# One kernel, the pieces of neighbouring batches at other steps: where three engines meet in a batch

## The chip, the cores and the metric

The kernel runs on one core of one Trainium2 chip. The time is that of the device for one execution, in microseconds (us). Before the change the median of 3 runs is 987.08 us (986.96 to 987.7).

Engines are named as in the profile: PE is TensorE's matmul, PEld its weight load, DVE is VectorE, ACT is ScalarE, POOL is GpSimd, SP is SyncE, which issues most DMAs.

## The reference

One transformer layer over 16 batches of 512 tokens of 128 numbers, 16 heads of 8, and a feed-forward part with one shared expert and 32 routed ones, each token going to one of them:

```python
mod = (_silu(L0_c) @ L0_wmod).reshape(L0_c.shape[0], 6, 1, -1)      # sa, ca, ga, sb, cb, gb
h = _layernorm(x, axis=-1) * (1 + ca) + sa
x = x + ga * _L0_attn_ref(h, ...)          # q, k rms-normed per head, softmax(q k^T) v, then @ Wo.T
h = _layernorm(x, axis=-1) * (1 + cb) + sb
x = x + gb * _L0_ffn_ref(h, ...)
# in _L0_ffn_ref:
shared_out = _swiglu(x, shared_gate_w, shared_up_w, shared_down_w)
topk_ids, topk_val = jnp.argmax(x @ gate_w, axis=-1), jnp.max(x @ gate_w, axis=-1)
order = jnp.argsort(topk_ids)
sorted_x = (x * jax.nn.sigmoid(topk_val)[:, None])[order]
# ragged gate, up and down matmuls by expert over sorted_x, then back to the old order: routed_out
return shared_out + routed_out
```

## The kernel before

The 16 batches are gone through one after the other, and each engine's program for them is written out in full: `attend(b, ...)` of each engine is called for b = 0 to 15. Every engine works through its own list in order and waits at semaphores for the others, so the place of a piece in the list of its engine is all that sets when it can run.

The attention of a batch takes 32 steps s on TensorE. Step s computes the scores of two heads against 128 keys (`scores`, L1220, into one of two buffers sc) and, at odd s, the values of four heads for the two steps whose exponentials are done (`values`, L1231, into one of two buffers pv, one for a group of four heads). ScalarE makes one exponential of 1024 columns for each step (`exps`, L551). Scores s may not begin before exponential s - 2 has ended, since the two share a buffer. After the 8 steps of a group ScalarE copies pv out (`evacuate`, L575), TensorE transposes the copy back into pv (`transpose_o`, L1239) and VectorE divides by the sum (`normalise`, L789 and L791); only then may the group after next use that pv.

Between these steps stand the pieces of two other batches. Of the batch after (nxt): the transposes of its normed input (`a_transpose_h`, L1156), its copy hT on VectorE (L704), four projections to q, k and v (`a_project`, L1165), each squared by ScalarE (L556) and copied by VectorE (`a_copy_qkv`, L709 and L711), the root of the mean squares (`a_sum_squares`, L715, and `a_inverse_rms`, twelve small operations from L721 on), `a_normed` (L740), the stack of high and low halves (`a_stack_queries` L746, `a_stack_keys` L563 on ScalarE, `a_stack_low` L755), its four transposes (`a_transpose_stack`, L1181) and their copies (`a_copy_stack`, L762). All four projections use the one bank ps_a, each after VectorE's copy of the one before. Of the batch before (prev): the last group's division, the transposes of its output (L1247) and the copy (L798), the output projection (`c_project`, L1253), residual and layer norm (`c_residual`, `c_center` L821, `c_modulate` L830), transposes and their copy tT (L1259, L569), the router (`c_logit` L1265, `c_route` on VectorE from L838 on), the ranks of the tokens within their experts (`c_count`, L1275 to L1278, `c_find_place` from L858 on), the shared expert in four steps (`c_ffn_step` L1292 and L1293, `c_ffn_tanh` L584, `c_ffn_act` L878 and L881, all through ps_a, so one step after the other), its last matmuls (`c_downs`, L1300) and `c_shared` (L886). GpSimd makes the roots of the variances, writes rows scaled by the sigmoid (L480) and scatters them to their experts' places in HBM (L488).

The tables FFN_SLOTS, STACK_SLOTS, LOGIT_SLOTS, PROJECT_SLOTS and KEYS_SLOTS, and numbers in the `attend` functions, say at which step s a piece stands on TensorE and ScalarE. On VectorE the order of the calls in its `attend` is the order of the work. Batch 0 has no prev, batch 15 no nxt. After batch 15 its own pieces are finished alone, a table of the experts' tiles is made, and the tiles of 128 rows go through the routed experts.

Of the kernel before, what the change touches and what calls it, by code (L numbers as in the profile page):

```python
# [35 lines left out]
T = N // 128  # L36
# [49 lines left out]
def layer(nc, x, Wq, Wk, Wv, Wo, qn_w, kn_w, gate_w, sg_w, su_w, sd_w, rg_w, ru_w, rd_w, c, wmod, out):  # L86
    ctx = ExitStack()
    with ctx:
# [179 lines left out]
        FFN_SLOTS = (18, 20, 22, 24)  # L268
        STACK_SLOTS = (26, 27, 28, 29)
        LOGIT_SLOTS = (17, 18)  # L270
        PROJECT_SLOTS = (2, 4, 6, 9)
        KEYS_SLOTS = (20, 22)
# [153 lines left out]
        def _(pool):  # L426
# [56 lines left out]
            def c_scatter(b):  # L483
# [52 lines left out]
        def _(act):  # L536
# [53 lines left out]
            def attend(b, p, later, first):  # L590
                for s in range(PAIRS):
                    exps(b, s)
                    if s in (10, 18, 26):
                        evacuate(b, (s - 10) // 8)
# [6 lines left out]
                    if not first:  # L601
                        prev = b.plus(-1)
                        if s == 15:
                            c_copy_hT(prev)
                        if s == 2:
# [3 lines left out]
                        if s == 21:  # L609
# [44 lines left out]
        def _(dve):  # L654
# [229 lines left out]
            def c_shared(b):  # L884
                dve.wait_ge(c_down, b.at(1, 1))
# [70 lines left out]
            def attend(b, p, later, first):  # L956
                nxt, prev, q = b.plus(1), b.plus(-1), 1 - p
                if later:
                    a_copy_hT(nxt)
                    a_copy_qkv(nxt, q, 0)  # L960
                if not first:
                    normalise(prev, G - 1)
                if later:
                    a_copy_qkv(nxt, q, 1)
                    a_copy_qkv(nxt, q, 2)
                if not first:
                    c_copy_oT(prev)
                if not first:
                    c_residual(prev)
                    c_center(prev)  # L970
                if later:
                    a_copy_qkv(nxt, q, 3)
                if not first:
                    c_modulate(prev)
                normalise(b, 0)
                if later:
                    a_sum_squares(nxt)
                    a_inverse_rms(nxt)
                    a_normed(nxt)
                if not first:  # L980
                    c_ffn_act(prev, 0)
                    c_route(prev)
                if later:
                    a_stack_queries(nxt)
                if not first:
                    c_ffn_act(prev, 1)
                    c_find_place(prev)
                normalise(b, 1)
                if not first:
# [7 lines left out]
                if first:  # L997
                    dve.wait_ge(x_rest, 16)
                if later > 1:
                    a_statistics(b.plus(2))  # L1000
                if later:
                    a_copy_stack(nxt, q, 1)
                if not first:
# [3 lines left out]
                if later > 1:  # L1007
                    a_center(b.plus(2))
                if later:
                    a_copy_stack(nxt, q, 3)  # L1010
                normalise(b, 2)
                if later > 1:
                    a_modulate(b.plus(2))
                if later:
                    slow_shift(nxt, q)

# [110 lines left out]
        def _(pe):  # L1127
# [141 lines left out]
            def c_count(b):  # L1269
# [3 lines left out]
                for t in range(T):  # L1273
# [194 lines left out]
```

## Time and profile before

| | |
|---|---|
| median of 3 runs | 987.08 us |
| profiled execution | 988.72 us, span 986.9 us |
| PE busy | 865.6 us, 88% of the span |
| ACT busy | 663.0 us, 67% |
| DVE busy | 657.2 us, 67% |
| POOL busy | 271.0 us, 27% |
| mean granted clock of TensorE | 0.956 |

The profiled execution's time lies 1.6 us over the median; its span, from the first instruction to the last, 0.2 us under it. The chain of work that ended last lies on PE for 60% of the span, on DVE for 16%, on ACT for 9%; L1231 (values) has 16% of it and L1220 (scores) 9%. Busy shares are means over stages with different limits, so the section on rows looks at one batch, which repeats fourteen times.

A bar of a matmul ends when its results have left the array; the next can start before. So how long a matmul holds the engine is read from start to start.

### The profile page before, as it was taken

How to read it: one execution, taken by the hardware profiler on the slowest of the kernel's cores; microseconds unless marked ns; L12 is line 12 of the kernel's file. 1: busy time of each engine (PE TensorE's matmuls, PEld its weight loads, DVE VectorE, ACT ScalarE, POOL GpSimd, SP SyncE). 2: the span in 40 equal slices, each digit the busy share in tenths (PEclk: the TensorE clock that was granted, in tenths of full speed). 3: DMA queues.
4: the chain of work that ended last, by engine and by line, in shares of the span. 5: the costliest groups of instructions: out<-in, count | busy, mean ns of one | idle time of the engine just before them, and what ended most of it. 6: DMA issues, size and time to landing. Idle time of an engine off the chain costs nothing.

```text
span 986.9 us, 19692 instructions
## 1 busy us (share of the span) xinstructions
PE 865.6 (88%) x5894; PEld 391.7 (40%) x5895; DVE 657.2 (67%) x2196; ACT 663.0 (67%) x1044; POOL 271.0 (27%) x306
## 2 busy tenths in 40 slices
PE   3789999999999999999999999999999666999993
PEld 1223434343433333334334343434333243666662
DVE  8445868676776768585858686867655444777772
ACT  1487787878787878787878778787878402444440
POOL 1000202020202121221203020202021231888886
PEclk8589999999999999999999999999999957999996
DMA  3860011010101010101010000101010564566652
GB/s 112 267 206 7 23 29 39 12 46 5 50 1 50 1 50 2 50 6 45 17 34 23 29 23 28 40 11 45 2 45 1 178 194 117 102 105 103 102 99 30
DMA packets 58098, 57.43 MB, mean 58 GB/s; under 512 B 7632, under 2 KB 49632, under 8 KB 58000
## 3 DMA queue, kind: packets, MB, share of 16 engines
q1 hardware_dynamic: 41648, 40.78, 14.6%
q0 software_dynamic: 15024, 13.94, 7.6%
q10 hardware_dynamic: 1328, 1.47, 0.5%
q8 instruction: 53, 0.87, 0.4%
q14 instruction: 45, 0.37, 0.1%
HBM read 34.80 MB, written 22.40 MB: 58 GB/s over the span
## 4 chain that ended last, share of the span: by engine, by line
PE 60%; DVE 16%; issue 10%; ACT 9%; DMA 2%; SPq 2%; POOL 0%; DVEq 0%; ACTq 0%; POOLq 0%
PE pv L1231 16%; PE sc L1220 9%; PE sc L1404 7%; ACT arena L551 6%; PE ps_a L1165 5%; PE ps_c L1300 3%; PE ps_a L1181 3%; PE ps_c L1253 2%; DVE ffn_t L878 2%; PE pv L1411 2%; PE ps_a L1418 2%; PE ps_c L1418 1%; PE pv L1239 1%; PE ps_c L1265 1%; DVE ffn_h L881 1%
## 5 line engine op out<-in xcount | busy, mean ns | idle before, releaser
L551 ACT ACTIVATE arena<-sc 128x1024 f32<-128x1024 f32 x512 | 508.4, 1030 | 126.5 <-PE sc L1220 126.4
L1231 PE MATMUL pv<-arena,vx 128*16 128x512 f32 x2048 | 272.7, 604 | 0.8 <-ACT arena L551 0.8
L1220 PE MATMUL sc<-arena 32*128 32x512 f16 x1024 | 182.2, 388 | 21.5 <-ACT arena L551 15.9
L521 POOL DMA_INDIRECT out<-o_tok,m_id x80 | 123.6, 1544 | 48.0 <-DVE o_tok L1098 32.0
L1220 PEld LDWEIGHTS sc<-arena 32*128 32x128 f16 x1024 | 44.7, 91 | 224.5 <-issue 100.3
L465 POOL TENSOR_SCALAR rstd_c<-mv_c 128x4 f32<-128x4 f32 x16 | 4.9, 308 | 337.4 <-DVE mv_c L814 337.4
L1404 PE MATMUL sc<-wgu,qk_sq 128*128 x160 | 87.6, 630 | 0.0
L488 POOL DMA_INDIRECT expert_rows<-rows,place_i x64 | 65.3, 1021 | 46.3 <-DVE place_i L872 31.7
L633 ACT ACTIVATE qk<-sc 128x256 f32<-128x256 f32 x80 | 30.7, 384 | 53.5 <-PE sc L1404 33.8
L709 DVE TENSOR_TENSOR qk<-ps_a,wn_all 128x256 f32<-128x256 f32 x61 | 25.6, 420 | 57.7 <-ACT qk_sq L556 57.7
L1165 PE MATMUL ps_a<-wT,hT 128*128 128x384 f32 x122 | 57.1, 551 | 7.5 <-DVE hT L704 7.5
L762 DVE COPY arena<-ps_a 128x1024 f16<-128x1024 f16 x46 | 31.7, 689 | 44.8 <-PE ps_a L1181 44.8
L477 POOL TENSOR_SCALAR score<-score 128x4 f32<-128x4 f32 x16 | 3.1, 192 | 195.7 <-ACT score L580 195.7
L1292 PE MATMUL ps_a<-tT,sg_sb 128*128 128x256 f32 x128 | 46.5, 446 | 11.7 <-DVE ffn_h L881 11.7
L1231 PEld LDWEIGHTS pv<-arena,vx 128*16 128x16 f32 x2048 | 33.5, 94 | 57.6 <-issue 48.0
L1181 PE MATMUL ps_a<-ident_h,stack 128*128 128x128 f16 x368 | 29.2, 224 | 19.4 <-DVE stack L755 11.1
L1091 DVE COPY qk_sq<-pv 128x256 f32<-128x256 f32 x80 | 33.9, 424 | 17.4 <-PE pv L1411 15.2
L878 DVE SCALAR_TENSOR_TENSOR ffn_t<-ffn_t,ps_a 128x256 f32<-128x256 f32 x64 | 26.6, 416 | 24.1 <-ACT ffn_t L584 23.8
L584 ACT ACTIVATE ffn_t<-ps_a 128x256 f32<-128x256 f32 x64 | 24.6, 384 | 25.8 <-PE ps_a L1293 21.0
L789 DVE RECIPROCAL rec<-pv 128x16 f32<-128x16 f32 x64 | 16.0, 250 | 38.5 <-PE pv L1239 38.5
L556 ACT ACTIVATE qk_sq<-ps_a 128x256 f32<-128x256 f32 x61 | 23.7, 389 | 26.4 <-PE ps_a L1165 26.3
L1081 DVE SCALAR_TENSOR_TENSOR qk<-qk,sc 128x256 f32<-128x256 f32 x80 | 33.0, 412 | 12.8 <-ACT qk L633 10.2
(211 smaller groups left out, 1396.4 us busy)
## 6 DMA issues: line engine op xcount, KB each, us to landing
stack<-expert_rows SPq DMA_DIRECT2D x71, 130.0 KB, 2.1
mod_c<-mod_rows SPq DMA_DIRECT2D x16, 256.0 KB, 3.3
wgu<-in_L_ffn_routed_gate_w SPq DMA_DIRECT2D x1, 4096.0 KB, 16.9
wgu<-in_L_ffn_routed_up_w SPq DMA_DIRECT2D x1, 4096.0 KB, 28.3
out<-z SPq DMA_DIRECT2D x16, 256.0 KB, 3.7
expert_rows<-pad_rows SPq DMA_DIRECT2D x16, 130.0 KB, 4.0
mod_a<-mod_rows SPq DMA_DIRECT2D x15, 128.0 KB, 2.9
hT<-expert_rows SPq DMA_DIRECT2D x10, 130.0 KB
```

Source lines behind the costliest of these rows:

```text
L488: pl.indirect_dma_start(rows_dram, bass.IndirectOffsetOnAxis(place_i[:, t:t + 1].bitcast(U32), 0), rows[:, t, :], None, bounds_check=ALL_R ...
L521: pl.indirect_dma_start(out_rows, bass.IndirectOffsetOnAxis(m_id[r][:, :].bitcast(U32), 0), m_y[r % RY], None, bounds_check=TOKENS - 1, oo ...
L551: nc.scalar.activation(probs[s % NP], sc[s % 2][:, :], ACT.Exp, scale=c_reg).then_inc(exp_done, 1)
L878: v.scalar_tensor_tensor(ffn_t[:, j % 2, :], ffn_t[:, j % 2, :], 1.0, ps_a[:, 0:N // 2], ALU.add, ALU.mult)\
L1081: v.scalar_tensor_tensor(m_t[r % 2][:, :], m_t[r % 2][:, :], 1.0, sc[r % 2][:, 0:I], ALU.add, ALU.mult)\
L1091: v.tensor_copy(m_hT[r % 2][:, :], pv[1][:, 0:I]).then_inc(m_hT_sb, 1)
L1165: te.matmul(banks[t % len(banks)][:, 0:3 * D], hT[:, t * 128:(t + 1) * 128], wT[:, 0:3, :].rearrange("p w d -> p (w d)"), start=True, stop ...
L1181: last = te.transpose(ps[:, side, g, :], stack[:, side, t, g * HG:(g + 1) * HG, :] .rearrange("p h c -> p (h c)"), ident_h[:, :])
L1220: last = te.matmul(sc[s % 2][:, n * N:(n + 1) * N], qks[p][q, 1, g, t * 128:(t + 1) * 128], qks[p][q, 0, g, :], start=True, stop=True)
L1231: last = te.matmul(pv[g % 2][32 * j:32 * j + 16, :], vx[p][:, t, g * HG + j, :], probs[(2 * u + j // 2) % NP][:, j % 2 * N:(j % 2 + 1) * N ...
L1292: te.matmul(ps_a[:, 0:N // 2], sg_sb[:, k * 128:(k + 1) * 128], tokens, start=True, stop=True)
L1404: te.matmul(sc[r % 2][:, 0:2 * I], m_xT[r % 2][:, :], wgu[:, expert(r), :].rearrange("p o i -> p (o i)"), start=True, stop=True).then_inc( ...
```

## The change

The tables of steps are changed and extended, so that nearly every piece has its step in a table; on VectorE calls are put in another order. Of the tables two lines stand for all; the others move projections to 4, 6, 8, 10 (from 2, 4, 6, 9), the input's transposes to 2 (1), the copies of pv to 11, 17, 28 and 2 of the next batch (10, 18, 26, 2), their transposes to 14, 20, 30 and 4 (12, 20, 28, 4), the router's four matmuls to 17, 17, 19, 20 (17, 17, 18, 18, the first of them ahead of the values), the first FFN step to 17 (18), the last matmuls to 28 (27), the fourth stack transposes to 30 (29), the keys' copies to 19, 21 (20, 22) and the sigmoid to 23 (21).

Two pieces change in themselves. The ranks, which took a matmul for each pair of tiles (14 of 32 columns), take five of 128, 96, 64, 32 and 128 columns over the same sums. And the scatter of the rows to their experts no longer checks its indices against a bound. The last matmuls of the shared expert now add to their semaphore once for each of the four tiles, and `c_shared` waits for all four.

```diff
-        STACK_SLOTS = (26, 27, 28, 29)
+        STACK_SLOTS = (26, 27, 28, 30)
...
                     pl.indirect_dma_start(rows_dram, bass.IndirectOffsetOnAxis(place_i[:, t:t + 1].bitcast(U32), 0),
-                                          rows[:, t, :], None, bounds_check=ALL_ROWS + 127, oob_is_err=False)\
-                        .then_inc(c_scat, 16)
+                                          rows[:, t, :], None).then_inc(c_scat, 16)
...
             def c_shared(b):
-                dve.wait_ge(c_down, b.at(1, 1))
+                dve.wait_ge(c_down, b.at(T, T))
...
                 if later:
                     a_copy_hT(nxt)
-                    a_copy_qkv(nxt, q, 0)
                 if not first:
                     normalise(prev, G - 1)
                 if later:
+                    a_copy_qkv(nxt, q, 0)
                     a_copy_qkv(nxt, q, 1)
+                if not first:
+                    c_copy_oT(prev)
+                if later:
                     a_copy_qkv(nxt, q, 2)
...
                 if not first:
                     c_ffn_act(prev, 1)
                     c_find_place(prev)
-                normalise(b, 1)
-                if not first:
                     c_ffn_act(prev, 2)
                 if later:
                     a_stack_low(nxt)
                 if not first:
                     c_ffn_act(prev, 3)
+                normalise(b, 1)
...
                 need(pe, c_place, b.at(4, 0))
-                for t in range(T):
-                    o = ps_c[:, t * E:(t + 1) * E]
-                    te.matmul(o, ones_b[:, :], counts[:, :], start=True, stop=False)
-                    for u in range(t):
-                        te.matmul(o, ones_b[:, :], onehot[:, u, :], start=False, stop=False)
-                    last = te.matmul(o, before[:, :], onehot[:, t, :], start=False, stop=True)
-                last.then_inc(c_rank, 1)
+                o = ps_c[:, 0:T * E].rearrange("p (t e) -> p t e", e=E)
+                te.matmul(o, ones_b[:, :], counts[:, :].unsqueeze(1).to_broadcast([128, T, E]), start=True, stop=False)
+                for u in range(T - 1):
+                    te.matmul(o[:, u + 1:, :], ones_b[:, :], onehot[:, u:u + 1, :].to_broadcast([128, T - 1 - u, E]),
+                              start=False, stop=False)
+                te.matmul(o, before[:, :], onehot[:, :, :], start=False, stop=True).then_inc(c_rank, 1)
```

TensorE, steps 26 (after its scores) to 28 of a batch with neighbours, before: the transposes of the stack, the shared expert's last matmuls (L1300), and the output's transposes.

```order
L1181 MATMUL ps_a<-ident_h,stack 128x128 x8
L1220 MATMUL sc<-arena 128x512 x2
L1231 MATMUL pv<-arena,vx 16x512 x4
L1300 MATMUL ps_c<-sd_sb,ffn_h 128x128 x8
L1181 MATMUL ps_a<-ident_h,stack 128x128 x8
L1220 MATMUL sc<-arena 128x512 x2
L1181 MATMUL ps_a<-ident_h,stack 128x128 x8
L1239 MATMUL pv<-ident,oT 128x128 x4
```

And now; the last matmuls are L1306, the stack's transposes L1188, scores L1227, values L1238.

```order
L1188 MATMUL ps_a<-ident_h,stack 128x128 x8
L1227 MATMUL sc<-arena 128x512 x2
L1238 MATMUL pv<-arena,vx 16x512 x4
L1188 MATMUL ps_a<-ident_h,stack 128x128 x8
L1227 MATMUL sc<-arena 128x512 x2
L1306 MATMUL ps_c<-sd_sb,ffn_h 128x128 x8
L1188 MATMUL ps_a<-ident_h,stack 128x128 x8
```

The last matmuls moved from ahead of the second transposes to between the second and the third; the output's transposes left step 28.

VectorE, from the ranks' last operation to the first copy of the stack, before: L872 ends c_find_place, L789 and L791 are normalise(b, 1), L878 and L881 an activation of the shared expert, L755 the low halves.

```order
L872 CAST place_i<-place_f 128x4
L789 RECIPROCAL rec<-pv 128x16
L791 TENSOR_TENSOR o_tok<-pv,rec 128x4x32
L878 SCALAR_TENSOR_TENSOR ffn_t<-ffn_t,ps_a 128x256
L881 SCALAR_TENSOR_TENSOR ffn_h<-ffn_t,ps_a 128x256
L755 TENSOR_TENSOR stack<-qk,stack 128x16x8 x8
L878 SCALAR_TENSOR_TENSOR ffn_t<-ffn_t,ps_a 128x256
L881 SCALAR_TENSOR_TENSOR ffn_h<-ffn_t,ps_a 128x256
L762 COPY arena<-ps_a 128x8x128
```

And now, five lines further down in the file.

```order
L877 CAST place_i<-place_f 128x4
L883 SCALAR_TENSOR_TENSOR ffn_t<-ffn_t,ps_a 128x256
L886 SCALAR_TENSOR_TENSOR ffn_h<-ffn_t,ps_a 128x256
L760 TENSOR_TENSOR stack<-qk,stack 128x16x8 x8
L883 SCALAR_TENSOR_TENSOR ffn_t<-ffn_t,ps_a 128x256
L886 SCALAR_TENSOR_TENSOR ffn_h<-ffn_t,ps_a 128x256
L794 RECIPROCAL rec<-pv 128x16
L796 TENSOR_TENSOR o_tok<-pv,rec 128x4x32
L767 COPY arena<-ps_a 128x8x128
```

normalise(b, 1) moved behind the low halves and the last activation.

VectorE, from the projection's last copy on, now: L826 is c_center, L720 a_sum_squares, L835 c_modulate, L726 the first of the twelve operations, L794 and L796 normalise(b, 0), L745 a_normed. Before, c_modulate and normalise(b, 0) stood ahead of a_sum_squares.

```order
L826 SCALAR_TENSOR_TENSOR h_c<-z,mv_c,mod_c 128x128 x4
L720 TENSOR_REDUCE ss<-qk_sq 128x128
L835 SCALAR_TENSOR_TENSOR h_c<-h_c,rstd_c,mod_c 128x128 x4
L726 TENSOR_SCALAR ss<-ss 128x128
...
L794 RECIPROCAL rec<-pv 128x16
L796 TENSOR_TENSOR o_tok<-pv,rec 128x4x32
L745 TENSOR_TENSOR qk<-qk,rs 128x1024
```

The division of the first group moved behind the root of the mean squares.

## Rows read from the trace of the kernel before

**Rows 1.** Busy time by stretch (batches 0, 5, 15): us, engines (instructions), PEclk, DMA share, GB/s

```profile
32.00:79.18 47.18, 40.30 (x240) 10.73 (x241) 21.57 (x75) 34.07 (x43) 3.40 (x5) 0.78 0.64 202
266.74:313.62 46.88, 43.59 (x322) 17.99 (x323) 33.08 (x115) 37.42 (x51) 8.65 (x12) 1.00 0.08 26
735.84:777.05 41.21, 38.19 (x278) 14.60 (x278) 16.63 (x59) 35.76 (x43) 7.33 (x10) 1.00 0.08 26
```

**Rows 2.** Timeline of PE, batch 5, steps 0 to 2: start, us, instruction [idle before <-releaser]

```profile
266.74 0.39 PE L1220 MATMUL sc<-arena 32*128 32x512 f16 x2 [0.22 <-ACT arena L551]
267.57 0.39 PE L1220 MATMUL sc<-arena 32*128 32x512 f16 x2 [0.43 <-ACT arena L551]
267.88 1.05 PE L1231 MATMUL pv<-arena,vx 128*16 128x512 f32 x8
268.87 0.66 PE L1156 MATMUL ps_a<-ident,h_a 128*128 128x128 f32 x4
269.46 0.39 PE L1220 MATMUL sc<-arena 32*128 32x512 f16 x2
270.31 0.91 PE L1165 MATMUL ps_a<-wT,hT 128*128 128x384 f32 x2 [0.46 <-DVE hT L704]
```

**Rows 3.** Timeline of PE, batch 5, steps 8 to 17, in part

```profile
278.58 1.16 PE L1253 MATMUL ps_c<-wT,tT 128*128 128x128 f32 x8
...
281.82 0.39 PE L1220 MATMUL sc<-arena 32*128 32x512 f16 x4
282.14 1.05 PE L1231 MATMUL pv<-arena,vx 128*16 128x512 f32 x8
...
286.88 1.05 PE L1231 MATMUL pv<-arena,vx 128*16 128x512 f32 x8
...
288.45 0.39 PE L1220 MATMUL sc<-arena 32*128 32x512 f16 x4
289.19 0.41 PE L1265 MATMUL ps_c<-gate_sb,tT 128*128 128x32 f32 x2 [0.35 <-ACT tT L569]
```

**Rows 4.** Timeline of ACT, batch 5, five exponentials from step 12 on

```profile
283.63 4.77 ACT L551 ACTIVATE arena<-sc 128x1024 f32<-128x1024 f32 x5
```

**Rows 5.** Timeline of PE, batch 5, steps 21 to 31 and the next scores, in part

```profile
297.11 0.19 PE L1275 MATMUL ps_c<-counts,ones_b 128*128 128x32 bf16 x1
...
297.56 0.39 PE L1220 MATMUL sc<-arena 32*128 32x512 f16 x2
...
300.25 0.39 PE L1220 MATMUL sc<-arena 32*128 32x512 f16 x2
301.28 0.70 PE L1292 MATMUL ps_a<-tT,sg_sb 128*128 128x256 f32 x2 [0.65 <-DVE ffn_h L881]
...
308.25 0.39 PE L1220 MATMUL sc<-arena 32*128 32x512 f16 x2
309.19 0.61 PE L1181 MATMUL ps_a<-ident_h,stack 128*128 128x128 f16 x8 [0.55 <-DVE arena L762]
...
312.35 1.05 PE L1231 MATMUL pv<-arena,vx 128*16 128x512 f32 x8
313.62 0.39 PE L1220 MATMUL sc<-arena 32*128 32x512 f16 x2 [0.22 <-ACT arena L551]
```

**Rows 6.** Timeline of DVE, batch 5, from the residual to normalise(b, 1), in part

```profile
279.77 0.69 DVE L803 TENSOR_TENSOR tmp_c<-ps_c,mod_c 128x512 f32<-128x512 f32 x1 [1.44 <-PE ps_c L1253]
...
293.20 0.42 DVE L878 SCALAR_TENSOR_TENSOR ffn_t<-ffn_t,ps_a 128x256 f32<-128x256 f32 x1 [0.86 <-ACT ffn_t L584]
...
298.22 0.89 DVE L862 TENSOR_TENSOR place<-place,first_row 128x128 f32<-128x128 f32 x1
...
299.87 0.25 DVE L789 RECIPROCAL rec<-pv 128x16 f32<-128x16 f32 x1
```

**Rows 7.** Timelines: POOL beside that, and DVE's same operation after batch 15

```profile
297.92 1.04 POOL L480 TENSOR_TENSOR rows<-h_c,score 128x512 f32<-128x512 f32 x1
796.81 0.28 DVE L862 TENSOR_TENSOR place<-place,first_row 128x128 f32<-128x128 f32 x1
```

More of the change, by code:

```diff
@@ L267, in layer @@
         W_LOADS = 16 * 6
-        FFN_SLOTS = (18, 20, 22, 24)
-        STACK_SLOTS = (26, 27, 28, 29)
-        LOGIT_SLOTS = (17, 18)
-        PROJECT_SLOTS = (2, 4, 6, 9)
-        KEYS_SLOTS = (20, 22)
+        A_TRANSPOSE_SLOT = 2
+        PROJECT_SLOTS = (4, 6, 8, 10)
+        KEYS_SLOTS = (19, 21)
+        STACK_SLOTS = (26, 27, 28, 30)
+        EVACUATE_SLOTS = (11, 17, 28, 34)
+        OUT_SLOTS = (14, 20, 30, 36)
+        C_TRANSPOSE_O_SLOT, C_PROJECT_SLOT, C_TRANSPOSE_H_SLOT, C_COPY_H_SLOT = 6, 8, 15, 15
+        LOGIT_SLOTS = (17, 17, 19, 20)
+        COUNT_SLOT, SIGMOID_SLOT = 21, 23
+        FFN_SLOTS = (17, 20, 22, 24)
+        DOWN_SLOTS = (28, 28, 28, 28)
         ONE_BANK = (ps_a[:, :],)
@@ L592, in attend @@
                     exps(b, s)
[L593 to L594 removed]
+                    if s in EVACUATE_SLOTS:
+                        evacuate(b, EVACUATE_SLOTS.index(s))
                     if later:
@@ L973, in attend @@
                 if not first:
-                    c_modulate(prev)
-                normalise(b, 0)
+                    c_center(prev)
                 if later:
                     a_sum_squares(nxt)
+                if not first:
+                    c_modulate(prev)
+                if later:
                     a_inverse_rms(nxt)
+                normalise(b, 0)
+                if first:
+                    dve.wait_ge(x_rest, 16)
+                if later:
                     a_normed(nxt)
@@ L985, in attend @@
                 if not first:
+                    c_route(prev)
                     c_ffn_act(prev, 1)
                     c_find_place(prev)
-                normalise(b, 1)
-                if not first:
                     c_ffn_act(prev, 2)
@@ L1002, in attend @@
                     a_copy_stack(nxt, q, 1)
+                if later > 1:
+                    a_center(b.plus(2))
                 if not first:
@@ L1006, in attend @@
                     a_copy_stack(nxt, q, 2)
-                if later > 1:
-                    a_center(b.plus(2))
-                if later:
                     a_copy_stack(nxt, q, 3)
-                normalise(b, 2)
                 if later > 1:
@@ L1015, in attend @@
                     slow_shift(nxt, q)
+                normalise(b, 2)
             batches(attend)
@@ L1293, in c_ffn_step, with c_downs @@
                 te.matmul(ps_a[:, N // 2:], su_sb[:, k * 128:(k + 1) * 128], tokens, start=True, stop=True).then_inc(c_ffn_ps, 1)
-            def c_downs(b):
-                pe.wait_ge(c_ffn, b.at(C_FFN, C_FFN))
-                pe.wait_ge(c_place, b.at(4, 4))
-                for t in range(T):
-                    for k in range(IK):
-                        last = te.matmul(ps_c[:, t * D:(t + 1) * D], ffn_h[:, k, t * 128:(t + 1) * 128], sd_sb[:, k, :],
-                                         start=(k == 0), stop=(k == IK - 1))
+            def c_downs(b, t):
+                if t == 0:
+                    pe.wait_ge(c_ffn, b.at(C_FFN, C_FFN))
+                    pe.wait_ge(c_place, b.at(4, 4))
+                for k in range(IK):
+                    last = te.matmul(ps_c[:, t * D:(t + 1) * D], ffn_h[:, k, t * 128:(t + 1) * 128], sd_sb[:, k, :],
+                                     start=(k == 0), stop=(k == IK - 1))
                 last.then_inc(c_down, 1)
@@ L1316, in attend @@
                     scores(b, p, s)
-                    if not first and s in LOGIT_SLOTS:
-                        c_logit(prev, 2 * LOGIT_SLOTS.index(s))
                     if s % 2 and s > 1:
@@ L1378, in _ @@
                 c_ffn_step(b, j, None)
-            c_downs(b)
+            for t in range(T):
+                c_downs(b, t)
             pe.wait_ge(exp_w_in, 32)
```

37 lines of the change are left out of this document (17 added, 20 removed).

## The prediction

> **What bounds the kernel now.** I read the busy times by stretch first. Batches 1 to 14 are alike: 46.88 us each, TensorE busy for 43.59 of them, ScalarE for 37.42, VectorE for 33.08, with TensorE's clock at its full level (1.00, which is 2.4 GHz) [rows 1]. So TensorE sets the time of this stage, and what it stands still there, 46.88 - 43.59 = 3.3 us a batch, is all that another order can win, save for work that it drops. Fourteen such stretches run from the first scores of batch 1 to those of batch 15; batch 0 (47.18 us) has no batch before it and batch 15 (41.21 us) none after it. What follows, the token rounds of the experts, keeps its code.
>
> Next I read TensorE's timeline of batch 5, from start to start, since what a matmul hands on to the next is shorter than its bar. Undisturbed, a scores step hands on after 0.32 us (267.57 to 267.88), the values of two steps after 0.99, four transposes after 0.59 [rows 2]. Two scores steps side by side, an even and then an odd one, go as one: x4 at 281.82 hands on at 282.14, again 0.32 [rows 3]. What is longer is a wait; there are six places:
> - Over the batch's edge: values to scores 313.62 - 312.35 = 1.27, which is 0.28 too long, and 267.57 - 266.74 = 0.83, which is 0.51 too long, both on ScalarE's exponentials [rows 2, 5]: 0.79.
> - Step 2, projection on the copy hT: 270.31 - 269.46 = 0.85, so 0.53 [rows 2].
> - Steps 11 to 14, on exponentials, which ScalarE runs back to back there (five in 4.77 us, 0.95 each) [rows 3, 4]: from 282.14 to 286.88 is 4.74; two values, four scores steps that do not pair and one group of transposes are 1.98 + 1.28 + 0.59 = 3.85. So 0.9.
> - Step 17, router on the copy tT: 289.19 - 288.45 = 0.74, so 0.42 [rows 3].
> - Step 24, the last FFN step on VectorE's ffn_h: 301.28 - 300.25 = 1.03, so 0.71 [rows 5].
> - Step 28, stack transposes on VectorE's copy: 309.19 - 308.25 = 0.94, so 0.62 [rows 5].
>
> Together 4.0, more than 3.3 because a bar outlasts its handover.
>
> **The change, part by part** (us a batch).
> *The edge.* Scores 30 and 31 went as one pair behind light steps; now step 30 holds stack transposes and four output transposes, so ScalarE has caught up when the next batch begins. Scores 0 and 1 can go as a pair instead of 30 and 31. Exponential 31 ends about 1.5 after scores 31 are issued (0.95 of its own [rows 4] and half a us of handovers, an estimate), and scores 31 and the values take 0.32 + 0.99, so scores 1 still waits 0.2. Gain 0.79 - 0.2 = 0.6.
> *hT.* The input transposes move from step 1 to 2, the first projection from 2 to 4. Between them now lie two scores steps and values, 1.63 us, where the copy needs 270.31 - 269.46, that is 0.85. The wait goes: 0.5.
> *Steps 11 to 14.* Evacuation 0 moves to step 11, output transposes 0 to 14, so the pair is 12 and 13. ScalarE still has four exponentials and a copy there (some 4.2 us) against TensorE's 3.8: 0.4 stays, gain 0.5.
> *tT.* Now values stand between the copy and the router's first matmul, which moved behind them: 0.99 against a wait of 0.42. Gain 0.4.
> *Scores 18 and 19* become a pair, since the last router matmuls left step 18: 0.3.
> *VectorE's chain and the FFN.* This is the step that decides. VectorE works in one queue from the residual (279.77), which starts 1.19 after the output projection (278.58), to the last FFN step's operand. Today, from 279.77 to 299.87, it takes 20.10 with 0.86 of idle time [rows 3, 6]; the third activation adds two operations of 0.42. The changed order holds the same operations in that stretch (only normalise(b, 1) leaves it, which today stands between 299.87 and the activation), so the chain is 20.10 - 0.86 + 0.84 = 20.1 and ends 1.19 + 20.1, with 0.1 to hand over 21.4, after the projection. TensorE's own way over the same steps is 300.25 + 0.32 - 278.58 = 22.0, less its waits of 0.9 and 0.42, the new pair's 0.3 and 0.2 of rank matmuls: 20.2, and with the 0.4 that stays, 20.6. So VectorE is late by 0.8 if nothing in its chain gets shorter. Two of its operations may: place plus first_row takes 0.89 beside a GpSimd multiply (297.92 for 1.04) and 0.28 in the last batch, where that had long ended [rows 6, 7]. That multiply follows the sigmoid, which moves from step 21 to 23, so it will miss this operation: minus 0.6. The modulation, too, now runs after GpSimd's copy and not beside it. So the wait lies between 0 and 0.8; I take 0.5 against 0.71 now, spread over the rank matmuls and FFN steps 2 and 3: gain 0.2.
> *The stack's transposes.* The shared FFN's last matmuls now stand between stack transposes 1 and 2 and give the copy 1.9 us: the 0.62 goes. But the GpSimd multiply that missed place must land somewhere: behind the sigmoid of step 23 it meets the low halves of the stack (eight subtractions), and holds up to 0.6 of them. Stack transposes 0 wait for the activation behind those. By rows 6 and 7 the operation beside it ended only when GpSimd's had (298.96); I take half, 0.3. Gain 0.3, bounds 0 and 0.6.
> *Ranks.* Fourteen matmuls take 0.45 with the handover (297.11 to 297.56) [rows 5]; five, some wider, cost no more than that and no less than a third: gain 0 to 0.3, I take 0.2.
> *Hidden.* Scatters without a bounds check: no row shows one, so dearer or cheaper; GpSimd is busy 8.65 of 46.88 [rows 1] and only the next input root stands behind its scatters, so even 2 us more would lie in its idle time. The four increments for one on the last matmuls are awaited as one. normalise(b, 1) and (b, 2) move back; TensorE's values of step 27 need the first. It starts with the end of the last activation, as stack transposes 0 do, and takes 0.5 (twice some 0.25 [rows 6]); these and scores 27 take 0.6 + 0.3 [rows 5, 2], so it is done 0.4 early.
>
> Sum: 0.6 + 0.5 + 0.5 + 0.4 + 0.3 + 0.2 + 0.3 + 0.2 = 3.0, over 14 batches 42. The edges fall outside. Batch 15 has the waits of steps 11 to 24 and no stack; ScalarE is busy for 35.76 of its 41.21, so at most 5.4; I take 2. Batch 0 runs partly at the lower clock (0.78 on average) [rows 1] and may start its third exponential an exponential earlier: 0 to 3, I take 1. In all 45 off the profiled execution's 988.7 gives 943.7; the median of the runs shown is 1.6 lower, so 942.
>
> **Rivals.**
> *GpSimd's multiply holds the low halves in full.* Then the stack's transposes lose 0.6 and not 0.3, and the time is 14 x 0.3 = 4 more: 946. For: place plus first_row waited to GpSimd's end, and the subtractions too read two operands from SBUF. Against: these are eight short ones, and the multiply may slip between. Chance 0.25. The Trainium skill ("SBUF — State Buffer", Who interferes with whom) has it as a rule: a VectorE instruction with two SBUF inputs contends with a GpSimd instruction that reads SBUF, and the one that comes later blocks fully. By that rule this is what happens; the trace agrees in place plus first_row, 0.89 against 0.28 [rows 6, 7].
> *VectorE becomes the bound.* For: its chain is today's only in length; in the new order it has no idle 0.86 left as a cushion, and normalise(b, 0), which frees the buffer for the values of step 19, stands behind the root (twelve dependent operations). ScalarE's stack copies of step 19 wait for the same chain. Against: by the sums it is late by 0.8 at most. If contention puts 1.7 more on it, the gain is 3.0 - 1.7 = 1.3: 14 x 1.3 + 3 = 21, so 966. Chance 0.14.
> *All waits go.* VectorE saves both blocked operations, GpSimd's multiply hits nothing, scores 1 and 13 come in time: 3.0 + 0.2 + 0.4 + 0.5 + 0.3 = 4.4, 14 x 4.4 + 4 = 66, so 921. Against: ScalarE's own load in steps 11 to 14. Chance 0.10.
> *Slower.* normalise(b, 1) now stands behind the stack's low halves and the last activation; values of step 27 wait for it, and with TensorE stand the scores of step 28 and every exponential behind. Its cushion is 0.4; each us beyond that is a us a batch, and it turns the sum from 3.0 + 0.4 + 0.2 (the edges) = 3.6 late. At 5 late: 14 x (4.6 - 3.0) = 22 more, 3 off, so 1006. For: in one queue any late operand holds all behind. Against: no row shows a lateness above 1. Chance 0.04.
> *Nothing.* The waits move and none goes, because each place is the same lap of TensorE, ScalarE and VectorE: 987. Against: the six waits have different sources. Chance 0.03.
>
> **How the numbers follow.** The forecast has 0.44, the multiply held in full 0.25; together, with 0.4 a batch to either side and the edges' 3, they reach from 933 to 955. With part of the two cases beside them the range is 926 to 960. Less than 0.2% (2 us) cannot be told from no change: faster 0.93, same 0.03, slower 0.04.
>
> **What would show it.** Stretches between first scores of 43.5 to 44.2; hT, tT and the copy gone from TensorE's waits; scores 18 and 19 as x4; VectorE without idle time from the residual to the third activation; place plus first_row at 0.28, and one slow subtraction of the stack instead. I am wrong if the stretches stay over 45, or if waits on o_tok or onehot appear above 0.5.

## The result, and the profile after

| | before | after |
|---|---|---|
| median, us (lowest to highest of 4 runs each) | 987.39 (986.96 to 988.76) | 932.5 (929.52 to 934.22) |
| profiled execution, us (span) | 988.72 (986.9) | 929.52 (927.6) |
| stretch of a batch, batches 1 to 14, most, us | 46.89 | 43.22 |
| batch 0, us, in the profiled execution | 47.18 | 40.34 |
| first scores of batch 15 to the end, us | 251.1 | 249.8 |

The ratio is 0.9439 (95% interval 0.9413 to 0.9465): the change takes 5.6% off. The forecast was 942 us, so it named the sign and most of the size. Between the two profiled executions the span fell by 59.3 us: 14 stretches from the first scores of batch 1 to those of batch 15 give 656.65 - 605.1 = 51.5, batch 0 gives 6.8, what follows the first scores of batch 15 gives 1.3, and the first scores came 0.3 later.

Busy time by stretch of the changed kernel (batches 0, 5, 15; us, engines with instructions, granted clock, DMA share, GB/s):

```profile
32.29:72.63 40.34, 35.29 (x240) 9.87 (x240) 21.29 (x75) 34.10 (x43) 3.40 (x5) 0.90 0.76 238
245.09:288.31 43.22, 42.77 (x317) 17.89 (x313) 32.59 (x115) 37.30 (x51) 8.99 (x12) 1.00 0.09 28
677.78:718.58 40.80, 38.59 (x281) 14.40 (x278) 16.14 (x59) 35.39 (x44) 7.29 (x10) 1.00 0.11 32
```

Against [rows 1], batch 5: TensorE's idle time fell from 3.29 us to 0.45. Its busy time fell from 43.59 to 42.77: one more pair of scores steps goes as one (0.32), there are fewer rank matmuls (0.13), and bars between which a wait stood now overlap. VectorE and ScalarE do the same work. TensorE still sets the time, and by its bars it now stands still for 1% of it.

The list of TensorE's waits in batch 5 of the kernel before (266.74 to 313.62). Columns: what waited, for what; us in total, times, longest.

```profile
PE sc L1220 <- ACT arena L551: 0.9, 3, 0.4
PE ps_a L1292 <- DVE ffn_h L881: 0.6, 1, 0.6
PE ps_a L1181 <- DVE arena L762: 0.6, 1, 0.6
PE ps_a L1165 <- DVE hT L704: 0.5, 1, 0.5
PE ps_c L1265 <- ACT tT L569: 0.3, 1, 0.3
```

The same list for batch 5 of the changed kernel (245.09 to 288.31), whole:

```profile
PE ps_a L1188 <- DVE ffn_h L886: 0.4, 1, 0.4
```

Five entries are gone and one came that wasn't there: the stack's transposes (L1188) wait for the last activation. TensorE's timeline of the changed kernel, batch 5, the places that answer to [rows 2, 3, 5] (start, us, instruction):

```profile
245.09 0.59 PE L1227 MATMUL sc<-arena 32*128 32x512 f16 x4
245.62 1.05 PE L1238 MATMUL pv<-arena,vx 128*16 128x512 f32 x8
...
248.82 0.39 PE L1227 MATMUL sc<-arena 32*128 32x512 f16 x2
249.14 0.91 PE L1172 MATMUL ps_a<-wT,hT 128*128 128x384 f32 x2
...
260.45 0.62 PE L1227 MATMUL sc<-arena 32*128 32x512 f16 x4
261.00 1.05 PE L1238 MATMUL pv<-arena,vx 128*16 128x512 f32 x8
262.09 0.39 PE L1227 MATMUL sc<-arena 32*128 32x512 f16 x2
...
272.70 0.23 PE L1281 MATMUL ps_c<-counts,ones_b 128*128 128x128 bf16 x1
...
273.02 0.39 PE L1227 MATMUL sc<-arena 32*128 32x512 f16 x2
273.40 0.70 PE L1298 MATMUL ps_a<-tT,sg_sb 128*128 128x256 f32 x2
...
275.77 0.39 PE L1227 MATMUL sc<-arena 32*128 32x512 f16 x2
276.08 0.70 PE L1298 MATMUL ps_a<-tT,sg_sb 128*128 128x256 f32 x2
...
278.45 0.39 PE L1227 MATMUL sc<-arena 32*128 32x512 f16 x2
279.25 0.61 PE L1188 MATMUL ps_a<-ident_h,stack 128*128 128x128 f16 x8 [0.41 <-DVE ffn_h L886]
```

Read from start to start: the first projection follows its scores in 0.32 (no wait on hT left), the third FFN step follows in 0.38 and the last in 0.31 (it was 1.03), the five rank matmuls take 0.32. What is left: the first pair of the batch hands on after 0.53, that is 0.2 late; the pair of steps 12 and 13 and the values behind it after 0.55 and 1.09, 0.33 late; and the stack's transposes after 0.80, 0.48 late: 1.0 in all, part of which lies under bars.

Why the stack's transposes wait shows on VectorE and GpSimd of the same batch (timelines, each engine's rows in their order):

```profile
256.92 0.68 DVE L808 TENSOR_TENSOR tmp_c<-ps_c,mod_c 128x512 f32<-128x512 f32 x1
...
262.46 1.13 DVE L835 SCALAR_TENSOR_TENSOR h_c<-h_c,rstd_c,mod_c 128x128 f32<-128x128 f32 x4
...
273.75 0.28 DVE L867 TENSOR_TENSOR place<-place,first_row 128x128 f32<-128x128 f32 x1
275.44 0.42 DVE L886 SCALAR_TENSOR_TENSOR ffn_h<-ffn_t,ps_a 128x256 f32<-128x256 f32 x1
275.78 2.54 DVE L760 TENSOR_TENSOR stack<-qk,stack 128x128 f16<-128x128 f32 x8
278.69 0.42 DVE L886 SCALAR_TENSOR_TENSOR ffn_h<-ffn_t,ps_a 128x256 f32<-128x256 f32 x1
...
276.88 1.09 POOL L486 TENSOR_TENSOR rows<-h_c,score 128x512 f32<-128x512 f32 x1
```

GpSimd's multiply has left place plus first_row (0.28, against 0.89 in [rows 6]) and now falls among the eight subtractions that make the stack's low halves. They take 2.54 us. Over the whole program the group by tile (count: shortest, median and longest of one in ns) shows what one of them takes:

```profile
L760 DVE TENSOR_TENSOR stack<-qk,stack x128: 277/284/1131, 26.1 to 667.5; 128x128 f16<-128x128 f32 x128
```

Seven go at 0.28 us and one a batch is held, for 1.13, until the multiply ends. The last activation stands behind them and ends at 279.11, and TensorE goes on at 279.25.

### The profile page after: what moved, and what is told of

The parts are those of the page before. It is cut to its first block, busy times and chain, and to the rows that moved or that the text cites. A ratio compares the mean times of both kernels' runs of the same rounds, so it can differ in the third digit from the quotient of the medians.

```text
span 927.6 us, 19341 instructions
## 1 busy us (share of the span) xinstructions
PE 848.8 (92%) x5750; PEld 388.8 (42%) x5751; DVE 648.0 (70%) x2196; ACT 660.1 (71%) x1044; POOL 275.9 (30%) x306
## 3 DMA queue, kind: packets, MB, share of 16 engines
q10 hardware_dynamic: 1328, 1.47, 0.5%
## 4 chain that ended last, share of the span: by engine, by line
PE 75%; DVE 12%; issue 5%; DMA 2%; SPq 2%; ACT 2%; POOL 1%; POOLq 0%; DVEq 0%; ACTq 0%
PE pv L1238 22%; PE sc L1227 13%; PE sc L1410 7%; PE ps_a L1172 5%; DVE stack L760 4%; PE ps_c L1306 3%; PE pv L1246 3%; PE ps_a L1188 3%; PE ps_a L1298 3%; PE ps_a L1299 2%; PE ps_c L1272 2%; PE pv L1417 2%; PE ps_c L1424 2%; PE ps_a L1424 2%; PE ps_c L1260 1%
## 5 line engine op out<-in xcount | busy, mean ns | idle before, releaser
L1238 PE MATMUL pv<-arena,vx 128*16 128x512 f32 x2048 | 270.1, 599 | 0.3
L1227 PE MATMUL sc<-arena 32*128 32x512 f16 x1024 | 182.3, 387 | 5.4 <-ACT arena L556 3.6
L1227 PEld LDWEIGHTS sc<-arena 32*128 32x128 f16 x1024 | 45.5, 91 | 218.1 <-issue 128.8
L483 POOL TENSOR_SCALAR score<-score 128x4 f32<-128x4 f32 x16 | 5.2, 325 | 220.8 <-ACT score L585 220.8
L1238 PEld LDWEIGHTS pv<-arena,vx 128*16 128x16 f32 x2048 | 33.5, 94 | 59.2 <-issue 37.8
L794 DVE RECIPROCAL rec<-pv 128x16 f32<-128x16 f32 x64 | 16.1, 252 | 40.4 <-PE pv L1246 40.3
L1188 PE MATMUL ps_a<-ident_h,stack 128*128 128x128 f16 x368 | 28.6, 221 | 17.0 <-DVE stack L760 11.1
L633 ACT COPY qk_sq<-pv 128x128 f32<-128x128 f32 x81 | 21.6, 266 | 29.6 <-PE pv L1396 29.1
L760 DVE TENSOR_TENSOR stack<-qk,stack 128x128 f16<-128x128 f32 x128 | 38.2, 369 | 4.9 <-ACT stack L568 4.9
L1417 PEld LDWEIGHTS pv<-ident,qk 128*128 128x128 f32 x160 | 22.4, 141 | 43.1 <-issue 39.5
L1246 PE MATMUL pv<-ident,oT 128*128 128x128 f32 x256 | 39.6, 277 | 0.7 <-ACT oT L580 0.7
```

What stands on the lines that cost most here:

```text
L760: last = v.tensor_tensor(stack[:, side, t, :, k * DH:(k + 1) * DH], heads_of(t, side), stack[:, side, t, :, 0:DH], ALU.subtract)
L1188: last = te.transpose(ps[:, side, g, :], stack[:, side, t, g * HG:(g + 1) * HG, :] .rearrange("p h c -> p (h c)"), ident_h[:, :])
L1227: last = te.matmul(sc[s % 2][:, n * N:(n + 1) * N], qks[p][q, 1, g, t * 128:(t + 1) * 128], qks[p][q, 0, g, :], start=True, stop=True)
L1238: last = te.matmul(pv[g % 2][32 * j:32 * j + 16, :], vx[p][:, t, g * HG + j, :], probs[(2 * u + j // 2) % NP][:, j % 2 * N:(j % 2 + 1) * N ...
L1246: last = te.transpose(pv[g % 2][:, t * 128:(t + 1) * 128], oT[g % 2][:, t * 128:(t + 1) * 128], ident[:, :])
L1417: last = te.transpose(pv[1][:, k * 128:(k + 1) * 128], m_h[r % 2][:, k * 128:(k + 1) * 128], ident[:, :])
```

## The experiments

My theory after this reading: the steady gain is the removal of waits one by one, and the one wait left is GpSimd's multiply among the low halves. Its rival: TensorE's last wait belongs to VectorE's load as such, whatever GpSimd does. And for batch 0, whose gain was seven times what I had put down, the rivals were the new order and the granted clock.

**Sigmoid later.** GpSimd's multiply is released by ScalarE's sigmoid; this moves it behind the low halves.

```diff
-        COUNT_SLOT, SIGMOID_SLOT = 21, 23
+        COUNT_SLOT, SIGMOID_SLOT = 21, 25
```

> The changed kernel with the sigmoid at step 25 in place of 23, so that GpSimd's multiply comes after the low halves of the stack. Theory (contention): the subtractions go back from 2.54 to 1.70 us, the last activation ends before stack transposes 0 are due, their wait of 0.48 us goes, and a stretch falls from 43.22 to about 42.75: 14 x 0.47 = 6.6 us, so about 926. Rival (the lap is bound elsewhere, or the scatters, which now start 2 us later, hold up the root of the next input): stretches of 43.1 to 43.3, time as the changed kernel, 930 to 934.

Measured: 923.8 us, ratio to the kernel before 0.9373 (0.9354 to 0.9392), stretches of 42.76. VectorE, GpSimd and TensorE in batch 5:

```profile
274.06 1.70 DVE L760 TENSOR_TENSOR stack<-qk,stack 128x128 f16<-128x128 f32 x8
...
277.55 1.04 POOL L486 TENSOR_TENSOR rows<-h_c,score 128x512 f32<-128x512 f32 x1
...
276.73 0.39 PE L1227 MATMUL sc<-arena 32*128 32x512 f16 x2
277.05 0.62 PE L1188 MATMUL ps_a<-ident_h,stack 128*128 128x128 f16 x8
```

The low halves are back at 1.70, the stack's transposes follow in 0.32, and the list of TensorE's waits for the batch is empty. So the multiply made that wait, and its price was 43.22 - 42.76 = 0.46 us a batch. The interval's upper end (0.9392) lies below the lower end of the change's (0.9413): this version beats both kernels.

The changed kernel shows the same by itself in one batch. In batch 2 the sigmoid came later beside the low halves:

```profile
146.56 1.70 DVE L760 TENSOR_TENSOR stack<-qk,stack 128x128 f16<-128x128 f32 x8
...
148.07 1.09 POOL L486 TENSOR_TENSOR rows<-h_c,score 128x512 f32<-128x512 f32 x1
```

The last subtraction had begun when the multiply started; none is held, and that stretch is 42.76 too.

**Sigmoid earlier.** The same line with 21, 21.

> The changed kernel with the sigmoid at step 21 as before. Theory (contention): GpSimd's multiply meets place plus first_row again, which goes from 0.28 to about 0.89, and the subtractions go from 2.54 to 1.70; the 0.6 lost ahead of the third activation shows as a wait of FFN step 3 of up to 0.5, that of stack transposes 0 falls to under 0.2: stretches of 43.0 to 43.4. Rival (the subtractions are slow for a reason of their own): they stay at 2.5 and place at 0.28.

Measured: 928.94 us in one execution, stretches of 42.81 in most batches: better than expected. The multiply goes back among the index operations, but at another place. VectorE and GpSimd in batch 5:

```profile
275.77 0.29 DVE L872 TENSOR_TENSOR place<-place,onehot 128x128 f32<-128x128 f32 x1
276.10 0.29 DVE L874 TENSOR_REDUCE place_f<-place 128x4 f32<-128x128 f32 x1
276.42 0.57 DVE L877 CAST place_i<-place_f 128x4 int32<-128x4 f32 x1
...
275.85 1.11 POOL L486 TENSOR_TENSOR rows<-h_c,score 128x512 f32<-128x512 f32 x1
```

The product with onehot had begun just before the multiply and runs in full; the reduction beside it takes its usual 0.29; the cast of four numbers a partition, 0.17 elsewhere, is held until the multiply ends at 276.96. Held for 0.40 more than usual, it costs the batch 0.05 over the 42.76 without any hold; in batch 2 it was held 0.81 more (0.98), and that stretch is 43.20, 0.44 over. So VectorE has some 0.36 us of slack at this place, where the 0.84 among the low halves cost 0.46. In two batches, 6 and 9, the product with onehot came second and took 1.16; those stretches are 43.43 and 43.50 (42.93 and 43.01 with the sigmoid at step 25). Batch 6:

```profile
318.73 1.16 DVE L872 TENSOR_TENSOR place<-place,onehot 128x128 f32<-128x128 f32 x1
...
318.71 1.03 POOL L486 TENSOR_TENSOR rows<-h_c,score 128x512 f32<-128x512 f32 x1
```

The Trainium skill ("SBUF — State Buffer", Who interferes with whom) has it that a reduction never contends with GpSimd on this chip, that a VectorE instruction with two SBUF inputs does, that a cast can, and that whichever was issued first holds the ports to its end. The rows of this run agree with each part: the reduction took 0.29 beside the multiply, the product 0.29 when it came first and 1.16 when it came second, the cast 0.57.

**The order of before on VectorE, the new steps on TensorE and ScalarE.** All of VectorE's queue is as before; the rest is the changed kernel's.

```diff
                 if later:
                     a_copy_hT(nxt)
+                    a_copy_qkv(nxt, q, 0)
                 if not first:
                     normalise(prev, G - 1)
...
```

> The changed kernel with VectorE's calls in the order of before; TensorE and ScalarE keep the new steps. Theory (VectorE's queue decides at the FFN): the router's results come at step 20 and its operations stand ahead of the stack's queries again, and normalise(b, 1) ahead of the third activation, so FFN steps 2 and 3 wait 0.7 to 1 us more together with the ranks: stretches of 44.3 to 45.2 us. Rival (the steps on TensorE and ScalarE alone made the gain): 43.2 to 43.5.

Measured: 990.75 us in one execution, stretches of 46.57, and of 48.05 to 48.13 in six batches, where I had expected 44.3 to 45.2. The new steps on TensorE and ScalarE alone are worth nothing in the whole. TensorE and VectorE of batch 5 in this kernel:

```profile
273.96 0.91 PE L1170 MATMUL ps_a<-wT,hT 128*128 128x384 f32 x2
276.68 1.16 PE L1258 MATMUL ps_c<-wT,tT 128*128 128x128 f32 x8 [1.80 <-DVE tT L803]
...
275.40 0.42 DVE L714 TENSOR_TENSOR qk<-ps_a,wn_all 128x256 f32<-128x256 f32 x1 [2.28 <-ACT qk_sq L561]
275.74 0.28 DVE L716 COPY vx<-ps_a 128x128 f32<-128x128 f32 x1
275.94 0.68 DVE L803 COPY tT<-ps_c 128x512 f32<-128x512 f32 x1
```

The copy tT has been ready to run since its transposes ended at about 272.4, but it stands in VectorE's queue behind the third qkv copy, and that waits for a projection which the new steps issue only at 273.96. VectorE is idle for 2.28 us with work behind it, and TensorE stands still for the copy. I had not seen this: on the old steps the third projection came at step 6 and the output projection behind it, so the same order was harmless.

The slower six have a cause of their own (two neighbouring stretches of this kernel, batches 5 and 6):

```profile
264.11:310.67 46.56, 43.30 (x317) 17.89 (x314) 33.16 (x115) 37.44 (x51) 8.80 (x12) 1.00 0.09 27
310.67:358.73 48.06, 44.79 (x318) 18.73 (x315) 33.14 (x115) 37.46 (x51) 8.87 (x12) 0.96 0.07 24
```

In each of the six the granted clock went from 1.00 to 0.50 (from 2.4 GHz to 1.2) for 3.41 us. It fell at the earliest 0.1 us before TensorE's standstill of 1.8 us ended, at the latest 0.8 us after it, and TensorE was busy for 1.5 us more with the same matmuls. Eight batches with the same standstill kept the clock.

**One pair of that order turned round.**

```diff
                     a_copy_qkv(nxt, q, 1)
-                    a_copy_qkv(nxt, q, 2)
                 if not first:
                     c_copy_oT(prev)
+                if later:
+                    a_copy_qkv(nxt, q, 2)
```

> The order of the kernel before on VectorE with the new steps on TensorE and ScalarE, as in the run before, but with the copy of the attention output (that the output projection waits for) ahead of the third qkv copy instead of behind it. If that one pair made the wait of 1.8 us at the output projection, this wait is gone and a stretch is 46.57 - 2.0 = 44.4 to 44.7 us, with the waits of the FFN (0.8 together) and of the stack transposes (0.65) left: what I had expected of the old order as a whole. Rival, that the old order is late all along, and the wait moves to the next place: above 45.5.

Measured: 950.67 us in one execution, stretches of 44.50. TensorE's waits in a batch of it:

```profile
PE ps_a L1297 <- DVE ffn_h L886: 0.8, 2, 0.5
PE ps_a L1187 <- DVE ffn_h L886: 0.6, 1, 0.6
```

As expected: that pair made 2.07 us of the batch, and what the rest of VectorE's new order is worth is 44.50 - 43.22 = 1.28. It goes to the FFN's waits and the stack's.

**Normalisation of group 1 back ahead of the third activation.**

```diff
                     c_find_place(prev)
+                normalise(b, 1)
+                if not first:
                     c_ffn_act(prev, 2)
...
-                normalise(b, 1)
```

> The changed kernel with the normalisation of group 1 back between the index chain and the third activation on VectorE (two operations, 0.57 us with what lies between them) instead of behind the last activation. If VectorE's queue has no cushion from the residual to the last activation, FFN step 3 waits some 0.35 us (it has no wait now), stack transposes 0 come 0.57 to 0.75 us later than now, and a stretch is 43.8 to 44.0 us. Rival, that this normalisation's place costs nothing, since VectorE is ahead of TensorE by as much: 43.2.

Measured: stretches of 43.50 (934.74 us in one execution). The last FFN step follows its scores in 0.43, a wait of 0.11, and the stack's transposes wait for 0.65 and not 0.48 (batch 6 of this run):

```profile
322.78 0.39 PE L1228 MATMUL sc<-arena 32*128 32x512 f16 x2
323.21 0.70 PE L1299 MATMUL ps_a<-tT,sg_sb 128*128 128x256 f32 x2
...
326.55 0.61 PE L1189 MATMUL ps_a<-ident_h,stack 128*128 128x128 f16 x8 [0.58 <-DVE ffn_h L886]
```

It costs 0.28, so the place matters, but by half of what I had expected. The third activation begins 0.57 behind the start of the cast that ends the index operations (321.72 to 322.29), where in the changed kernel it begins 0.28 behind it (274.70 to 274.98): 0.29 later and not 0.57. In the changed kernel VectorE stood idle for 0.11 of that time, and in its queue neighbours overlap, by some 0.08 here.

**The shared FFN's last matmuls at step 27.**

```diff
-        DOWN_SLOTS = (28, 28, 28, 28)
+        DOWN_SLOTS = (27, 27, 27, 27)
```

> The changed kernel with the shared FFN's last sixteen matmuls at step 27, ahead of stack transposes 1, instead of step 28, ahead of stack transposes 2. If they were what covers VectorE's copy between stack transposes 1 and 2, the wait of 0.62 us of the kernel before comes back at step 28 and a stretch is 43.22 + 0.6 = 43.8 us. Rival, that the wait for the stack's low halves in front of stack transposes 0 (0.48) leaves VectorE time enough and the place of these matmuls is worth nothing: 43.2.

Measured: stretches of 43.83 (944.48 us in one execution), and the wait is back at its old place beside the other:

```profile
PE ps_a L1188 <- DVE arena L767: 0.6, 1, 0.6
PE ps_a L1188 <- DVE ffn_h L886: 0.4, 1, 0.4
```

So these matmuls are the cover of VectorE's copy, worth 0.61 a batch.

**Fourteen rank matmuls.** The five matmuls of the ranks replaced by the loop of before.

```diff
-                o = ps_c[:, 0:T * E].rearrange("p (t e) -> p t e", e=E)
...
+                for t in range(T):
+                    o = ps_c[:, t * E:(t + 1) * E]
+                    te.matmul(o, ones_b[:, :], counts[:, :], start=True, stop=False)
...
```

> The changed kernel with the fourteen rank matmuls of the kernel before instead of five; nothing else. From a scores step to the next step's matmul the ranks took 0.45 us with fourteen and 0.315 with five. If this is their whole worth, the ranks take 0.45 again, all behind them shifts by it, and a stretch is 43.22 + 0.13 = 43.35 us (14 x 0.13 = 1.8 us in the whole). Rival, that the time behind them is set by VectorE's chain and the multiply on GpSimd, so that TensorE had the 0.13 to spare: 43.22, as in the changed kernel.

Measured: stretches of 43.29 (930.7 us in one execution), between the two. The ranks take 0.45 again, but the FFN step behind them waits 0.06 less for VectorE, so the five are worth 0.07 a batch.

**Bounds check back on the scatters.**

```diff
-                                          rows[:, t, :], None).then_inc(c_scat, 16)
+                                          rows[:, t, :], None, bounds_check=ALL_ROWS + 127, oob_is_err=False)\
+                        .then_inc(c_scat, 16)
```

> The changed kernel with the bounds check back on the scatters, nothing else. GpSimd's issues of these scatters took 1.02 us each before and after, so the check should be free: steady stretches of 43.22 us. Rival, that dropping it bought some of the unlisted 0.3 us a batch: above 43.3. Its batch 0 is a third sample for the clock: 40.3 + 0.46 x (the us at 0.50 in it - 7.8).

Measured: stretches of 43.23. The check costs nothing here; GpSimd issues a scatter in 1.02 us with it and without. Its batch 0 is 44.32 with 13.65 us at 0.50, where I had reckoned 43.0.

**Batch 0 with its old input steps.** The input transposes at step 1 and the projections at 2, 4, 6 and 9 in batch 0 alone.

```diff
+        FIRST_TRANSPOSE_SLOT, FIRST_PROJECT_SLOTS = 1, (2, 4, 6, 9)
...
-                        if s in PROJECT_SLOTS:
-                            a_project(nxt, PROJECT_SLOTS.index(s))
+                        project = FIRST_PROJECT_SLOTS if first else PROJECT_SLOTS
+                        if s in project:
+                            a_project(nxt, project.index(s))
...
```

> The changed kernel with the old steps of the input's transposes (1) and projections (2, 4, 6, 9) in batch 0 alone. Theory (clock): batch 0 took 40.3 us and not 47.2 because TensorE's low level ended at 40 us and not at 46, and did not come back at 67; with the old steps the low level lasts to about 46 again and batch 0 takes 44 to 47, time 936 to 939. Rival (only the third exponential runs earlier): the low level ends at 40 as now, batch 0 takes 41 to 42, time 933 to 934.

Measured: 932.26 us (931.24 to 935.39), ratio 0.9455 (0.943 to 0.9481), not to be told from the change. Its batch 0 is 42.92 in the profile, between the 41 to 42 and the 44 to 47 of the two expectations, with the clock at 0.50 for 11.4 us of it; by itself this didn't settle whether order or clock had moved.

**Both kernels once more, unchanged**, for second profiles.

> The kernel before, unchanged, for a second profile of it. In batch 0 the runs so far show 40.3 us with 7.8 us of the stretch at the granted clock 0.50 (the changed kernel), 43.0 with 13.7 us at 0.50 (sigmoid at step 21, whose batch 0 has the same work), so some 0.46 us for each us at 0.50; the kernel before had 47.18 with 21.0 us. If the clock and not the order made most of the 6.84 us between the two kernels, this batch 0 is 47.2 - 0.46 x (21.0 - the us at 0.50 of this run), for example 41.1 with 7.8 us; the steady stretches are 46.88 whatever the clock did there. Rival, that the old order itself is slow in batch 0: 46 to 47.2 with under 15 us at 0.50.

> The changed kernel, unchanged, for a second profile of it. Steady stretches of 43.22 us as in the first. By the theory that the granted clock sets batch 0, that stretch is 40.3 us + 0.46 x (the us at 0.50 in it - 7.8): 40.3 with 7.8 us, 43.0 with 13.7. Rival, that it belongs to the order: 40.3 whatever the clock.

Measured: before 986.3 us, steady stretches 46.88, batch 0 now 42.87; after 929.53, steady 43.23, batch 0 40.36. The window of batch 0 in the kernel before:

```profile
32.86:75.73 42.87, 35.98 (x241) 10.17 (x241) 21.48 (x75) 33.90 (x43) 3.40 (x5) 0.87 0.71 217
```

And in the changed kernel:

```profile
32.38:72.74 40.36, 35.31 (x240) 9.86 (x241) 21.30 (x75) 34.11 (x43) 3.40 (x5) 0.90 0.74 234
```

The kernel before, with no line altered, has a batch 0 of 47.18 with 21.0 us at the granted clock 0.50, and of 42.87 with 11.2 (reckoned beforehand: 47.2 - 0.46 x 9.8 = 42.7). The changed kernel's code runs batch 0 in 40.3 with 7.8 us at 0.50 and in 44.3 with 13.65 (the run with the bounds check). So the length of that level, which differs from execution to execution, moves batch 0 by more than the order does. With about the same time at 0.50 (11.2 to 11.4 us) the kernel before took 42.87, the run with the old input steps in batch 0 alone 42.92, and the run with normalisation 1 moved back, whose input steps are new, 41.98. That would leave about 0.9 for the order. But these are single executions, and two with nearly equal totals of the low level differ by 1.3 (see what stays open), so the 0.9 is a hint and not shown.

## Why the prediction was right, and where it missed

- *What bounds the kernel*: held. TensorE sets the time, and its waits were most of what there was to win. The 3.3 was not the ceiling that I took it for: 3.66 was won, because time lost from start to start, 4.0 by my own list, lies partly under bars, and because a pair and closer handovers save time that counts as busy.
- *The edge*: 0.6 forecast; 0.79 - 0.20 = 0.59 measured, with the 0.2 on the second scores that I had named. *hT*: 0.5; 0.53. *Steps 11 to 14*: 0.5; 0.9 - 0.33 = 0.57. *tT*: 0.4; 0.42. *Scores 18 and 19*: 0.3; 0.3, they go as four matmuls at 267.71.
- *VectorE's chain and the FFN*: the largest miss of a term. I forecast a gain of 0.2, with 0.5 of wait left; measured 0.71 - 0.07 = 0.64, with 0.07 left (the third step follows its scores in 0.38, against 0.31). The step that failed is "I take 0.5". My sum made VectorE late by 0.8 with nothing shortened. Place plus first_row then gave 0.61 (0.28 against 0.89), and the modulation 0.34: it takes 1.13 now that it runs behind GpSimd's copy, and took 1.47 beside it (row below, kernel before, batch 5). With VectorE's old order and the one pair turned round it runs beside the copy again and takes 1.47 again. Together that is more than the 0.8, and the chain from the residual (256.92) to the end of the third activation (275.86) took 18.94 instead of 20.1. I had named both savings, but put no number to the second, and subtracted only part of them.

```profile
284.28 1.47 DVE L830 SCALAR_TENSOR_TENSOR h_c<-h_c,rstd_c,mod_c 128x128 f32<-128x128 f32 x4
```

- *The stack's transposes*: 0.3 forecast as half of the multiply's hold; 0.14 measured. The rule of the first rival held: the operation beside the multiply waits until it ends (1.13 for one subtraction). "I take half" failed; the hold is 2.54 - 1.70 = 0.84, of which 0.48 reaches TensorE. The rival's mechanism is what happened, though its time, 946, is not, since the FFN's term, too small by 0.44, outweighed this one, too large by 0.16. That the two misses partly cancel in the number is luck.
- *Ranks*: 0.2 forecast; 0.13 at the place, and 0.07 in the stretch when they were put back. *Hidden edits*: at nothing, as forecast, for the bounds check (the four increments for one were not run by themselves); normalise(b, 1) behind the last activation is no cost but a gain of 0.28, which is part of the FFN's and the stack's terms above.
- *The sum*: 3.0 forecast, 46.88 - 43.22 = 3.66 measured. The terms measured give 0.59 + 0.53 + 0.57 + 0.42 + 0.3 + 0.64 + 0.14 + 0.13 = 3.32. Most of the 0.34 that remains is handovers that I had not counted, 0.1 in each of three places: the output projection, now issued right behind the third input projection, hands on after 0.99 (255.69 to 256.68) instead of 1.09, the first input projection after 0.75 (249.14 to 249.89) instead of 0.84, and the router's four matmuls take 1.05 together instead of 1.15. Of these terms only the ranks and the stack's (with the FFN's in part) were tested by putting an edit back; the edge, hT, steps 11 to 14, tT and the pair are read from the two timelines.
- *The edges*: what follows the first scores of batch 15 gave 1.3 where I took 2, and batch 0 gave 6.8 where I took 1. Between the second profiles they gave 2.6 and 2.5. So 4.3 of the 6.8 is the difference between two executions of the same kernel before, and how much of the rest is the order stays open. The medians, 54.9 apart, contain less of this than the two profiled executions, 59.2 apart.
- *What would show it*: hT, tT and the copy are gone from the waits, place plus first_row is at 0.28, one subtraction is slow, and VectorE is not idle on the way to the third activation but for 0.1. The stretches, 43.22, lie just under the 43.5 to 44.2 that I gave. "VectorE becomes the bound" did not come. The run with the old order on VectorE shows what the order of its queue decides: without the new order there the same steps on TensorE cost 3.35 a batch, though VectorE has no more work and stands idle for 2.28 us in a row.

What stays open: how long the granted clock is at 0.50 in batch 0, which no edit here controlled, and why runs with nearly equal totals of it differ by 1.3 us (43.0 and 44.3 with 13.7). In the run with the longer one it lies at 35.0 to 45.3 and again at 65.8 to 69.2, in the other at 32.2 to 45.8, so it may meet other work. VectorE's new order on the old steps of TensorE was not run either, so what that half is worth alone is not known.

## What to carry over

A step moved on one engine is worth what the other engines' queues allow: TensorE's new steps alone gave nothing, because one copy stood behind another that now waits longer, and turning that one pair round gave 2 us a batch. Before costing a move, look for each in-order queue at which instruction waits now and what stands behind it. When GpSimd's work must fall somewhere, choose its place by what is beside it on VectorE: two steps of its release were worth 0.46 us a batch. And compare steady stretches, not totals, when the start runs at a clock that differs between executions.

## What the hardware showed that I had not expected

- GpSimd's multiply of 1.03 to 1.11 us held at most one VectorE operation, until about its own end: a subtraction of 0.28 took 1.13, a product of 0.29 took 1.16, and a cast of 128x4 numbers 0.57 to 0.98 instead of 0.17, while a reduction beside it took its usual 0.29, and the shared expert's activation on VectorE, which reads one of its operands from PSUM, its 0.42 (batch 2 of the changed kernel).
- Batch 0 of the unaltered kernel before took 47.18 us with 21.0 us of it at the granted clock 0.50, and 42.87 with 11.2.
- A standstill of TensorE of 1.8 us went with 3.41 us at 0.50 around or behind its end in six batches of fourteen, which cost 1.5 us each; in the other eight batches the same standstill went with none.
